# Layer 1 of a graph network: reciprocals and attention weights in PSUM, one bank for the message sums

## The chip, the cores and the metric

The kernel runs on one core of one Trainium2 chip. The metric is the device time of one execution in microseconds (us), lower is better. Times of the kernel before are the median of three executions; the rows below come from one further execution, taken by the hardware profiler.

## The reference, cut to what matters

Two graph layers run one after the other over 100,000 nodes and 50,000 edges (dst is sorted). The change lies in layer 1, which computes a softmax per destination node and per weight element, over all edges that end in this node:

```python
w_m = (efeat @ W_msg + b_msg).reshape(E, 16, 16)
w_a = (efeat @ W_attn + b_attn).reshape(E, 16, 16)
h_src = feat[src][:, :, None]
e1 = w_m * h_src
e2 = w_a * h_src
seg_max = segment_max(e2, dst)
ex = exp(e2 - seg_max[dst])
denom = segment_sum(ex, dst)
attn = ex / denom[dst]
ft = segment_sum(e1 * attn, dst)
return ft.sum(axis=1)
```

## The kernel before, in words

Edges are cut into 392 tiles of 128 edges, one edge per partition. Layer 0 comes first (to about 800 us of the span), a stage over the nodes follows, then layer 1 from about 910 us to 1970 us, and last a stage that adds the rows at tile borders and writes the output. The change touches layer 1 alone.

Layer 1 works in **slots** of two tiles (a [128, 512] block of f32: two tiles of 16x16 weights). Four slots make a **chunk** of eight tiles, which is the size of one set of loads, of one set of 8 gathers and of one set of 8 scatters; there are 49 chunks and 196 slots. Every engine has its own function `slot(i, k)`, and `run_slots` calls it for slots 0 to 15 written out, then in a hardware loop of 8 slots (two chunks) per turn, then for the last slots written out. The order on each engine is the order of the statements in `slot`; semaphores alone tie the engines. In slot k, in this order (k-2 means the block that entered two slots earlier):

- **PE** (TensorE): edge weights of block k, first tile (L894, "A"); transposes of the running maxima of k-2 (L906); edge weights, second tile (L894); transposes of the attention scores of k-1 (L917); the sums of the exponentials per segment of k-4 into bank 5 (L925, "D"); the subtraction of the maximum for k-2 into bank 4 (L936, L939, "B"; in slots with k % 4 == 2 only L936); the sums of the weighted messages of k-5 into bank 6 or 7 (L947, "F"). F takes banks 6 and 7 in turn and waits for the copy-out of the block two before it.
- **ACT** (ScalarE): copy of the transposed maxima of k-2 (L1159); logarithm of the sums D of k-4 from bank 5 to `lnd` (L1165); exp of its negative into `Rd`, the reciprocal (L1167); copy of the sums F of k-6 to `asum` (L1173, semaphore `l1_ac`); a mask (L1179); exponentials of k-2 (L1190, or L1187 where VectorE did the subtraction) and a copy to `dd` (L1192).
- **DVE** (VectorE): edge weights times gathered node rows, first tile of k (L1675); attention weight times message of k-5 (L1683, called wv below: `at` times `En`); second tile (L1675); running maxima of k-1 (L1700); attention weights of k-4 (L1722, called at below: `ex` times `Rd`); the reduction of `asum` of k-6 (L1728). The work of normalising the next chunk's node rows lies between, and in the first slot of a chunk the mask "same segment" (L1662) stands at the end.
- **POOL** (GpSimd) does nothing but issue indirect DMAs: 8 gathers of node rows (L711) for a later chunk, then 8 scatters of results (L721) of an earlier one, in turn.
- **SP** issues the other DMAs: the border rows of each slot, and in the second slot of each chunk the loads for the next chunk (L591, L593, L594), after that slot's border rows.

The waits around the change: D waits until the logarithm of the block before has read bank 5 (`l1_ln`). The logarithm waits for `at` of two blocks before, since it is followed by the exp into `Rd[q]`. L1728 of a chunk's first block waits until the scatters of two chunks before have landed (`l1_put`), as it overwrites their source. L594's load must have landed before A of the next chunk's first slot.

Of the kernel before, what the change touches and what calls it, by code (L numbers as in the profile page):

```python
# [8 lines left out]
ALU = mybir.AluOpType  # L9
# [5 lines left out]
C = 16  # L15
# [63 lines left out]
def gnn_kernel(nc, x, src_cols, dst, dst_cols, dst_after, dst_rows, count, ends, end_cols, ea16T, ea8T, W1, b1, W2, b2, root8, bias8, ln_w,  # L79
# [11 lines left out]
    with ExitStack() as ctx:  # L91
# [136 lines left out]
        dd = [carve(P, 2 * W).rearrange("p (t w) -> p t w", t=2) for _ in range(2)]  # L228
        ex = [carve(P, 2 * W).rearrange("p (t w) -> p t w", t=2) for _ in range(2)]
        lnd = [carve(P, 2 * W).rearrange("p (t w) -> p t w", t=2) for _ in range(2)]  # L230
        Rd = [carve(P, 2 * W).rearrange("p (t w) -> p t w", t=2) for _ in range(2)]
        at = carve(P, 2 * W).rearrange("p (t w) -> p t w", t=2)
        wv = [carve(P, 2 * W).rearrange("p (t w) -> p t w", t=2) for _ in range(2)]
        asum = [carve(P, 2 * W) for _ in range(2)]
        fts = [carve(P, CT * C).rearrange("p (t c) -> p t c", t=CT) for _ in range(2)]


# [518 lines left out]
        def _(pe):  # L756
# [140 lines left out]
            def slot(i, k):  # L897
                if valid(i, k):
                    edge_weights(i, k, 0)
                if valid(i, k - 2):  # L900
                    n, q = 8 * i + k - 2, k % 2
                    pe.wait_ge(l1_M, n + 1)
                    wait_pos(pe, l1_MTc, n)
                    for t in range(2):
                        for h in range(2):
                            ins = pe.transpose(bank[3][0:P, (2 * t + h) * 128:(2 * t + h + 1) * 128],  # L906
                                               Mx[q][:, h, t * P:(t + 1) * P], ident_sb[:, :])
                    ins.then_inc(l1_MT, 1)
                if valid(i, k):
                    edge_weights(i, k, 1)  # L910
                if valid(i, k - 1):
                    n = 8 * i + k - 1
                    pe.wait_ge(l1_e, 2 * n + 2)
                    wait_pos(pe, l1_M, n)
                    for t in range(2):
                        for h in range(2):
                            ins = pe.transpose(bank[2][:, (2 * h + t) * P:(2 * h + t + 1) * P],  # L917
                                               En[(k - 1) % 8][:, t, 1, h * 128:(h + 1) * 128], ident_sb[0:P, 0:P])
                    ins.then_inc(l1_T, 1)
                if valid(i, k - 4):  # L920
                    n, q, b, s = 8 * i + k - 4, k % 2, ((k - 4) % 8) // 4, k % 4
                    pe.wait_ge(l1_ex, n + 1)
                    wait_pos(pe, l1_ln, n)
                    for t in range(2):
                        ins = pe.matmul(bank[5][0:P, t * W:(t + 1) * W], Sm[b][:, 2 * s + t, :], ex[q][:, t, :],  # L925
                                        start=True, stop=True)
                    ins.then_inc(l1_D, 1)
                if valid(i, k - 2):
                    n, q, b, s = 8 * i + k - 2, k % 2, ((k - 2) % 8) // 4, (k - 2) % 4
                    pe.wait_ge(l1_MTc, n + 1)  # L930
                    wait_pos(pe, l1_ex, n)
                    wait_pos(pe, l1_d, n)
                    pe.wait_ge(l1_L, n + 1)
                    alone = k % 4 in DVE_SUB
                    for t in range(2):
                        ins = pe.matmul(bank[4][0:P, t * W:(t + 1) * W], Lm[b][:, 2 * s + t, :], MT[q][:, t, :],  # L936
                                        start=True, stop=alone)
                        if not alone:
                            ins = pe.matmul(bank[4][0:P, t * W:(t + 1) * W], ident_sb[0:P, 0:P],  # L939
                                            En[(k - 2) % 8][:, t, 1, :], start=False, stop=True)  # L940
                    ins.then_inc(l1_B, 1)
                if valid(i, k - 5):
                    n, q, b, s = 8 * i + k - 5, (k - 5) % 2, ((k - 5) % 8) // 4, (k - 5) % 4
                    pe.wait_ge(l1_w, n + 1)
                    wait_pos(pe, l1_ac, n - 1)
                    for t in range(2):
                        ins = pe.matmul(bank[6 + q][0:P, t * W:(t + 1) * W], Sm[b][:, 2 * s + t, :], wv[q][:, t, :],  # L947
                                        start=True, stop=True)
                    ins.then_inc(l1_F, 1)

# [20 lines left out]
        def _(act):  # L971
# [182 lines left out]
            def slot(i, k):  # L1154
                if valid(i, k - 2):
                    n, q = 8 * i + k - 2, k % 2
                    act.wait_ge(l1_MT, n + 1)
                    wait_pos(act, l1_B, n - 1)
                    nc.scalar.activation(MT[q], both(bank[3][0:P, :]), ACT.Copy, scale=-1.0).then_inc(l1_MTc, 1)  # L1159
                if valid(i, k - 4):  # L1160
                    n, q = 8 * i + k - 4, k % 2
                    act.wait_ge(l1_D, n + 1)
                    wait_pos(act, l1_rowl[q], 8 * (n - k % 2))
                    wait_pos(act, l1_at, n - 1)
                    nc.scalar.activation(lnd[q], both(bank[5][0:P, :]), ACT.Ln).then_inc(l1_ln, 1)  # L1165
                    act.wait_ge(l1_ln, n + 1)
                    nc.scalar.activation(Rd[q], lnd[q], ACT.Exp, scale=-1.0).then_inc(l1_R, 1)  # L1167
                if valid(i, k - 6):
                    n, q = 8 * i + k - 6, (k - 6) % 2
                    act.wait_ge(l1_F, n + 1)  # L1170
                    wait_pos(act, l1_rowa[q], 8 * (n - (k - 6) % 2))
                    wait_pos(act, l1_Fc, n - 1)
                    nc.scalar.activation(asum[q], bank[6 + q][0:P, :], ACT.Copy).then_inc(l1_ac, 1)  # L1173
                if valid(i, k - 1):
                    n, b, s = 8 * i + k - 1, ((k - 1) % 8) // 4, (k - 1) % 4
                    act.wait_ge(l1_S, 2 * i + (k - 1) // 4 + 1)
                    wait_pos(act, l1_B, n - 7)
                    for t in range(2 * s, 2 * s + 2):
                        ins = nc.scalar.activation(Lm[b][:, t, :], Sm[b][:, t, :], ACT.Copy,  # L1179
                                                   scale=dc1[b][:, 1, t:t + 1])  # L1180
                    ins.then_inc(l1_L, 1)
                if valid(i, k - 2):
                    n, q = 8 * i + k - 2, k % 2
                    wait_pos(act, l1_at, n - 1)
                    if k % 4 in DVE_SUB:
                        act.wait_ge(l1_d, n + 1)
                        nc.scalar.activation(ex[q], dd[q], ACT.Exp).then_inc(l1_ex, 1)  # L1187
                    else:
                        act.wait_ge(l1_B, n + 1)
                        nc.scalar.activation(ex[q], both(bank[4][0:P, :]), ACT.Exp).then_inc(l1_ex, 1)  # L1190
                        wait_pos(act, l1_rowd[q], 16 * (n - k % 2))
                        nc.scalar.activation(dd[q], both(bank[4][0:P, :]), ACT.Copy).then_inc(l1_d, 1)  # L1192
                if k % 4 == 1 and valid(i, k + 3):
                    rows_squared(i, k // 4 + 1)
                if k % 4 == 2 and valid(i, k + 2):
                    rows_rstd(i, k // 4 + 1)
# [20 lines left out]
        def _(dve):  # L1217
# [448 lines left out]
            def slot(i, k):  # L1666
# [5 lines left out]
                for t in range(2):  # L1672
                    if valid(i, k):
                        dve.wait_ge(l1_A, 2 * n + t + 1)
                        V.tensor_tensor(En[k % 8][:, t, :, :].rearrange("p m (o i) -> p m o i", i=C),  # L1675
                                        bank[t][0:P, :].rearrange("p (m o i) -> p m o i", m=2, i=C),
                                        h1[b][:, 2 * s + t, :].rearrange("p (m o i) -> p m o i", m=1, o=1)
                                        .broadcast_to([P, 2, C, C]), ALU.mult).then_inc(l1_e, 1)
                    n5, q5 = 8 * i + k - 5, (k - 5) % 2
                    if t == 0 and valid(i, k - 5):  # L1680
                        dve.wait_ge(l1_at, n5 + 1)
                        wait_pos(dve, l1_F, n5 - 1)
                        V.tensor_tensor(wv[q5], at, En[(k - 5) % 8][:, :, 0, :], ALU.mult).then_inc(l1_w, 1)  # L1683
                if k % 4 == 1 and valid(i, k - 9):
                    c, b = 2 * i + (k - 9) // 4, ((k - 9) % 8) // 4
                    wait_pos(dve, l1_put[b], 128 * (i + (k - 9) // 8))
# [31 lines left out]
                if valid(i, k - 4):  # L1718
                    n, q = 8 * i + k - 4, k % 2
                    dve.wait_ge(l1_R, n + 1)  # L1720
                    wait_pos(dve, l1_w, n)
                    V.tensor_tensor(at, ex[q], Rd[q], ALU.mult).then_inc(l1_at, 1)  # L1722
                if valid(i, k - 6):
                    n, b, s, q = 8 * i + k - 6, ((k - 6) % 8) // 4, (k - 6) % 4, k % 2
                    dve.wait_ge(l1_ac, n + 1)
# [123 lines left out]
```

## Time and profile before

| what | value |
|---|---|
| median of 3 executions | 2063.95 us (2063.92 to 2067.76) |
| the profiled execution | 2072.52 us, its span 2070.4 us |
| PE, busy share of the span | 78% |
| DVE | 85% |
| ACT | 56% |
| POOL | 59% |
| granted TensorE clock, mean | 0.929 of full speed |

Shares are averages over the whole span, in which POOL has nothing to do for about 100 us between the layers and for 65 us at the end. A stretch within layer 1 has to be read by itself.

### The profile page before, as it was taken

What the parts mean: (1) busy time and instruction counts of PE and PEld (TensorE: products, weight loads), DVE (VectorE), ACT (ScalarE), POOL (GpSimd) and SP (SyncE); (2) the same over time, 40 slices, a digit from 0 to 9 for tenths busy, and PEclk for the clock granted to TensorE, in tenths of its full rate; (3) what the DMA queues carried; (4) which work ended last, traced back from release to release, by engine and by line L of the source; (5) the groups of instructions that cost most, each with busy time, mean ns of one, the idle gap of its engine ahead of it and who ended that gap; (6) DMA issues with size and microseconds to landing.
All of it is one profiled execution on the core that took longest, in us unless ns stands there. A gap on an engine that the chain in (4) does not pass through costs nothing.

```text
span 2070.4 us, 39049 instructions
## 1 busy us (share of the span) xinstructions
PE 1619.2 (78%) x7733; PEld 1194.6 (58%) x7733; DVE 1759.0 (85%) x3495; ACT 1154.5 (56%) x2603; POOL 1214.9 (59%) x1196
## 2 busy tenths in 40 slices
PE   2688888888888757539989898988989898898911
PEld 1455555555555455317777776777777677777711
DVE  5888888888888849849989999999999999999852
ACT  1434444444444455117767777777777777777720
POOL 6555565655556000044777777777777777777531
PEclk9889999999999978869999999999999999999955
DMA  6533333333333252542222222222222222222165
GB/s 197 178 75 72 75 76 78 72 75 77 75 77 74 61 144 64 141 118 55 74 62 56 80 56 81 57 69 68 60 78 57 81 57 74 64 61 78 33 157 156
DMA packets 287575, 173.11 MB, mean 84 GB/s; under 512 B 103618, under 2 KB 269406, under 8 KB 287384
## 3 DMA queue, kind: packets, MB, share of 16 engines
q1 hardware_dynamic: 230100, 143.95, 24.5%
q0 software_dynamic: 38240, 9.70, 4.9%
q10 hardware_dynamic: 19142, 18.56, 2.7%
q14 instruction: 76, 0.62, 0.1%
q8 instruction: 17, 0.28, 0.1%
HBM read 104.85 MB, written 68.07 MB: 84 GB/s over the span
## 4 chain that ended last, share of the span: by engine, by line
PE 28%; DVE 21%; DMA 15%; issue 13%; ACT 8%; SPq 8%; POOL 6%; ACTq 1%; DVEq 1%; POOLq 0%
DMA arena<-in_dst_dram 9%; PE psum L766 8%; PE psum L786 4%; PE psum L776 3%; ACT arena L1005 3%; POOL ft_tab L721 3%; SPq L591 2%; DMA out_dram<-arena 2%; POOL arena L711 2%; DVE arena L1675 2%; DVE arena L1700 2%; DVE arena L1722 2%; SPq L621 2%; DVE arena L1683 2%; PE psum L925 1%
## 5 line engine op out<-in xcount | busy, mean ns | idle before, releaser
L711 POOL DMA_INDIRECT arena<-x_tab,arena x392 | 380.5, 971 | 311.8 <-DMA arena<-in_src_cols_dram 193.4
L680 POOL DMA_INDIRECT arena<-in_x_dram,arena x392 | 391.9, 1000 | 277.8 <-DMA arena<-in_x_dram 154.3
L721 POOL DMA_INDIRECT ft_tab<-arena x392 | 425.5, 1086 | 132.2 <-issue 112.1
L1675 DVE TENSOR_TENSOR arena<-psum,arena 128x512 f32<-128x512 f32 x392 | 268.5, 686 | 28.3 <-PE psum L894 23.0
L936 PE MATMUL psum<-arena 128*128 128x256 f32 x784 | 236.0, 393 | 41.3 <-ACT arena L1159 41.1
L766 PE MATMUL psum<-w_sb,arena 128*128 128x256 f32 x784 | 230.5, 445 | 34.7 <-ACT arena L997 28.5
L1700 DVE TENSOR_TENSOR_SCAN arena<-arena,psum 128x256 f32<-128x256 f32 x392 | 246.6, 672 | 0.2 <-PE psum L917 0.2
L894 PE MATMUL psum<-wstack,arena 99*128 99x512 bf16 x392 | 151.5, 387 | 85.5 <-DMA arena<-in_dst_dram 76.7
L766 PEld LDWEIGHTS psum<-w_sb,arena 128*128 128x128 f32 x784 | 166.4, 224 | 86.3 <-ACT arena L997 30.1
L947 PE MATMUL psum<-arena 128*128 128x256 f32 x784 | 201.4, 379 | 2.3 <-DVE arena L1683 2.3
L925 PE MATMUL psum<-arena 128*128 128x256 f32 x784 | 202.1, 380 | 0.0
L936 PEld LDWEIGHTS psum<-arena 128*128 128x128 f32 x784 | 140.9, 190 | 96.2 <-ACT arena L1159 81.0
L939 PE MATMUL psum<-arena,ident_sb 128*128 128x256 f32 x588 | 174.9, 379 | 0.0
L1359 DVE TENSOR_TENSOR arena<-psum,arena 128x512 f32<-128x512 f32 x196 | 134.6, 687 | 44.3 <-PE psum L766 41.3
L1165 ACT ACTIVATE arena<-psum 128x512 f32<-128x512 f32 x196 | 117.0, 597 | 87.5 <-PE psum L925 86.1
L997 ACT ACTIVATE arena<-psum,b_sb 64x512 f32<-64x512 f32 x98 | 61.5, 676 | 186.9 <-PE psum L786 186.8
L947 PEld LDWEIGHTS psum<-arena 128*128 128x128 f32 x784 | 148.7, 190 | 23.3 <-DVE arena L1683 3.1
L1728 DVE TENSOR_REDUCE arena<-arena 128x32 f32<-128x512 f32 x196 | 133.6, 681 | 30.3 <-DMA ft_tab<-arena 29.3
L1190 ACT ACTIVATE arena<-psum 128x512 f32<-128x512 f32 x147 | 87.3, 594 | 121.7 <-DVE arena L1722 120.0
L1722 DVE TENSOR_TENSOR arena<-arena 128x512 f32<-128x512 f32 x196 | 134.4, 686 | 9.2 <-ACT arena L1167 8.5
L925 PEld LDWEIGHTS psum<-arena 128*128 128x128 f32 x784 | 134.0, 191 | 10.5 <-issue 0.3
L1407 DVE SCALAR_TENSOR_TENSOR arena<-arena,psum 128x136 f32<-128x136 f32 x391 | 136.4, 349 | 3.1 <-PE psum L776 1.4
(201 smaller groups left out, 3359.5 us busy)
## 6 DMA issues: line engine op xcount, KB each, us to landing
agg_tab<-arena SPq DMA_DIRECT2D x392, 68.0 KB
arena<-flag_tab SPq DMA_DIRECT2D x49, 512.0 KB
arena<-in_dst_dram SPq DMA_DIRECT2D x49, 512.0 KB
row_tab<-arena SPq DMA_DIRECT2D x784, 4.0 KB
agg_tab<-arena ACTq DMA_DIRECT2D x4, 1666.0 KB
arena<-agg_tab SPq DMA_DIRECT2D x8, 816.0 KB, 4.9
arena<-in_x_dram SPq DMA_DIRECT2D x50, 128.0 KB, 2.2
arena<-in_x_dram,arena POOLq DMA_INDIRECT x392
```

The lines of the kernel that those rows point to most:

```text
L680: pool.indirect_dma_start(out=xin[q][:, b, t, :], out_offset=None, in_=x, in_offset=bass.IndirectOffsetOnAxis(ap=src0[q][:, b * CT + t:b * ...
L711: pool.indirect_dma_start(out=rows1[b][:, t, :], out_offset=None, in_=x1_tab, in_offset=bass.IndirectOffsetOnAxis(ap=src1[b][:, t:t + 1], ...
L721: pool.indirect_dma_start(out=ft_tab, out_offset=bass.IndirectOffsetOnAxis(ap=sc1[b][:, t:t + 1], axis=0), in_=fts[b][:, t, :], in_offset= ...
L766: ins = pe.matmul(bank[s % 2][0:P, k * W:(k + 1) * W], hid[b][:, t * P:(t + 1) * P], w2_sb[:, :], start=True, stop=True)
L894: pe.matmul(bank[t][0:P, :], stk[b][:, (2 * s + t) * P:(2 * s + t + 1) * P], wstack[:, :], start=True, stop=True).then_inc(l1_A, 1)
L925: ins = pe.matmul(bank[5][0:P, t * W:(t + 1) * W], Sm[b][:, 2 * s + t, :], ex[q][:, t, :], start=True, stop=True)
L936: ins = pe.matmul(bank[4][0:P, t * W:(t + 1) * W], Lm[b][:, 2 * s + t, :], MT[q][:, t, :], start=True, stop=alone)
L939: ins = pe.matmul(bank[4][0:P, t * W:(t + 1) * W], ident_sb[0:P, 0:P], En[(k - 2) % 8][:, t, 1, :], start=False, stop=True)
L947: ins = pe.matmul(bank[6 + q][0:P, t * W:(t + 1) * W], Sm[b][:, 2 * s + t, :], wv[q][:, t, :], start=True, stop=True)
L1675: V.tensor_tensor(En[k % 8][:, t, :, :].rearrange("p m (o i) -> p m o i", i=C), bank[t][0:P, :].rearrange("p (m o i) -> p m o i", m=2, i=C ...
L1700: ins = V.tensor_tensor_scan(Mx[q][:, h, :], flg[b][:, 2 * s * P:(2 * s + 2) * P], bank[2][:, h * 2 * P:(h + 1) * 2 * P], 0.0, ALU.min, AL ...
L1722: V.tensor_tensor(at, ex[q], Rd[q], ALU.mult).then_inc(l1_at, 1)
```

## The change

Three things are done in layer 1. The reciprocal (exp at L1167) is written back into bank 5 in place of the sums, not into an SBUF tile. The attention weights (L1722) are read from there and written to bank 7, and L1683 reads them from bank 7; both VectorE instructions so read one operand from SBUF and one from PSUM, where both came from SBUF. The message sums F, which had banks 6 and 7 in turn, have bank 6 alone.

The waits follow: D now waits until `at` of the block before has read bank 5 (`l1_at`, n), not only its logarithm. F now waits for the copy-out of the block directly before it (`l1_ac`, n in place of n - 1). The logarithm's wait for `l1_at` is gone. No instruction is added, removed or moved on any engine. The freed SBUF is not used (one line keeps the place of the tiles behind it high enough for another stage's tiles).

```diff
@@ tiles of layer 1
-        Rd = [carve(P, 2 * W).rearrange("p (t w) -> p t w", t=2) for _ in range(2)]
-        at = carve(P, 2 * W).rearrange("p (t w) -> p t w", t=2)
         wv = [carve(P, 2 * W).rearrange("p (t w) -> p t w", t=2) for _ in range(2)]
         asum = [carve(P, 2 * W) for _ in range(2)]
+        place[0] = max(place[0], base1 + 20 * ENDS + 2 * EG * C + 3 * NN * C)
@@ TensorE, slot
                     pe.wait_ge(l1_ex, n + 1)
-                    wait_pos(pe, l1_ln, n)
+                    wait_pos(pe, l1_at, n)
                     for t in range(2):
                         ins = pe.matmul(bank[5][0:P, t * W:(t + 1) * W], Sm[b][:, 2 * s + t, :], ex[q][:, t, :],
...
                     pe.wait_ge(l1_w, n + 1)
-                    wait_pos(pe, l1_ac, n - 1)
+                    wait_pos(pe, l1_ac, n)
                     for t in range(2):
-                        ins = pe.matmul(bank[6 + q][0:P, t * W:(t + 1) * W], Sm[b][:, 2 * s + t, :], wv[q][:, t, :],
+                        ins = pe.matmul(bank[6][0:P, t * W:(t + 1) * W], Sm[b][:, 2 * s + t, :], wv[q][:, t, :],
@@ ScalarE, slot
-                    wait_pos(act, l1_at, n - 1)
                     nc.scalar.activation(lnd[q], both(bank[5][0:P, :]), ACT.Ln).then_inc(l1_ln, 1)
                     act.wait_ge(l1_ln, n + 1)
-                    nc.scalar.activation(Rd[q], lnd[q], ACT.Exp, scale=-1.0).then_inc(l1_R, 1)
+                    nc.scalar.activation(both(bank[5][0:P, :]), lnd[q], ACT.Exp, scale=-1.0).then_inc(l1_R, 1)
...
-                    nc.scalar.activation(asum[q], bank[6 + q][0:P, :], ACT.Copy).then_inc(l1_ac, 1)
+                    nc.scalar.activation(asum[q], bank[6][0:P, :], ACT.Copy).then_inc(l1_ac, 1)
@@ VectorE, slot
-                        V.tensor_tensor(wv[q5], at, En[(k - 5) % 8][:, :, 0, :], ALU.mult).then_inc(l1_w, 1)
+                        V.tensor_tensor(wv[q5], both(bank[7][0:P, :]), En[(k - 5) % 8][:, :, 0, :], ALU.mult).then_inc(l1_w, 1)
...
-                    V.tensor_tensor(at, ex[q], Rd[q], ALU.mult).then_inc(l1_at, 1)
+                    V.tensor_tensor(both(bank[7][0:P, :]), ex[q], both(bank[5][0:P, :]), ALU.mult).then_inc(l1_at, 1)
```

## Rows read from the trace of the kernel before

**Rows 1.** Groups of instructions, POOL, 1086 to 1895 us: count, busy us, mean ns, idle before.
```profile
L721 POOL DMA_INDIRECT ft_tab<-arena x305 | 333.2, 1092 | 92.9 <-issue 86.9 <-DMA arena<-in_src_cols_dram 6.1
L711 POOL DMA_INDIRECT arena<-x_tab,arena x304 | 291.4, 959 | 92.8 <-issue 91.5 <-DVE arena L1728 1.2
```

**Rows 2.** The same view and stretch, VectorE.
```profile
L1675 DVE TENSOR_TENSOR arena<-psum,arena 128x512 f32<-128x512 f32 x304 | 208.4, 686 | 19.1 <-PE psum L894 15.6 <-DVE arena L1657 2.8 <-issue 0.6
...
L1728 DVE TENSOR_REDUCE arena<-arena 128x32 f32<-128x512 f32 x153 | 104.3, 681 | 28.2 <-DMA ft_tab<-arena 28.2
```

**Rows 3.** Timeline, L1662 at a chunk's start: start us, us; seven, then 38 cycles.
```profile
937.33 1.22 DVE L1662 TENSOR_TENSOR arena<-arena 128x1024 f32<-128x1024 int32 x1
...
1086.07 1.22 DVE L1662 TENSOR_TENSOR arena<-arena 128x1024 f32<-128x1024 int32 x1
...
1894.71 1.23 DVE L1662 TENSOR_TENSOR arena<-arena 128x1024 f32<-128x1024 int32 x1
```

**Rows 4.** Timeline of one chunk, four of POOL's scatters.
```profile
1108.19 1.40 POOL L721 DMA_INDIRECT ft_tab<-arena  x1 [0.30 <-issue]
1109.89 0.97 POOL L721 DMA_INDIRECT ft_tab<-arena  x1 [0.31 <-issue]
...
1112.45 1.17 POOL L721 DMA_INDIRECT ft_tab<-arena  x1 [0.30 <-DMA arena<-in_src_cols_dram]
1113.92 1.49 POOL L721 DMA_INDIRECT ft_tab<-arena  x1 [0.30 <-issue]
```

**Rows 5.** The same chunk, what VectorE ran when those scatters started.
```profile
1107.53 1.22 DVE L1662 TENSOR_TENSOR arena<-arena 128x1024 f32<-128x1024 int32 x1
...
1109.86 0.69 DVE L1675 TENSOR_TENSOR arena<-psum,arena 128x512 f32<-128x512 f32 x1
...
1112.08 0.69 DVE L1722 TENSOR_TENSOR arena<-arena 128x512 f32<-128x512 f32 x1
...
1113.87 0.69 DVE L1683 TENSOR_TENSOR arena<-arena 128x512 f32<-128x512 f32 x1
```

**Rows 6.** Timeline, a chunk's first slot: A, D, F, next slot's A on PE; ACT; DVE.
```profile
1102.51 0.39 PE L894 MATMUL psum<-wstack,arena 99*128 99x512 bf16 x1 [1.74 <-DMA arena<-in_dst_dram]
...
1103.83 1.03 PE L925 MATMUL psum<-arena 128*128 128x256 f32 x4
...
1105.03 0.60 ACT L1165 ACTIVATE arena<-psum 128x512 f32<-128x512 f32 x1 [1.06 <-PE psum L925]
...
1106.20 0.58 ACT L1173 ACTIVATE arena<-psum 128x512 f32<-128x512 f32 x1
...
1106.32 0.69 DVE L1722 TENSOR_TENSOR arena<-arena 128x512 f32<-128x512 f32 x1 [0.32 <-ACT arena L1167]
1106.42 1.03 PE L947 MATMUL psum<-arena 128*128 128x256 f32 x4
...
1107.29 0.38 PE L894 MATMUL psum<-wstack,arena 99*128 99x512 bf16 x1
```

**Rows 7.** Timeline, D and logarithm in the second slot; a released B before F, third slot.
```profile
1108.60 1.03 PE L925 MATMUL psum<-arena 128*128 128x256 f32 x4
...
1109.67 0.60 ACT L1165 ACTIVATE arena<-psum 128x512 f32<-128x512 f32 x1 [0.85 <-PE psum L925]
...
1113.97 0.60 ACT L1159 ACTIVATE arena<-psum 128x512 f32<-128x512 f32 x1
...
1114.62 1.13 PE L936 MATMUL psum<-arena 128*128 128x256 f32 x4 [0.22 <-ACT arena L1159]
...
1115.59 1.03 PE L947 MATMUL psum<-arena 128*128 128x256 f32 x4
```

**Rows 8.** Timeline, the load for the next chunk and that chunk's first A.
```profile
1118.06 0.38 SPq L594 DMA_DIRECT2D arena<-in_dst_dram  x1
...
1123.52 0.39 PE L894 MATMUL psum<-wstack,arena 99*128 99x512 bf16 x1 [1.30 <-DMA arena<-in_dst_dram]
```

**Rows 9.** Who waited for whom, 1086 to 1895 us: total us, times, longest.
```profile
PE psum L894 <- DMA arena<-in_dst_dram: 51.3, 38, 1.9
```

## The prediction

> **What bounds the kernel now.** The busy shares of the page come first, and they mislead: VectorE leads with 85%, POOL shows 59%. The change touches layer 1 alone, so I took a stretch out of its middle, 1086 to 1895 us, and read the groups of each engine there. POOL has 305 scatters and 304 gathers, busy 333.2 and 291.4 us, with 92.9 and 92.8 us of idle time before them, nearly all of it "issue", which is 0.30 us ahead of every one [rows 1]. Sum: 810 of 809 us. POOL is full from end to end. The reader is to see that idle time in equal pieces of 0.30 us is no slack: nothing is waited for in it. VectorE, with the higher share, has 28.2 us of waits of its reduction L1728 for scatters to land, 38 of them, one in each chunk, which is POOL pushing back, and 19.1 us before L1675 [rows 2]. One chunk takes (1894.71 - 1086.07) / 38 = 21.28 us [rows 3], and POOL's own time for it is 8 x (1.092 + 0.304) + 8 x (0.959 + 0.304) = 21.27 us [rows 1]. So POOL's issue of 16 indirect DMAs sets the pace. Without the scatter wait VectorE would need 21.28 - 28.2/38 = 20.5 us for a chunk [rows 2].
>
> Next, why a scatter takes 1.09 us in the mean. In one chunk's timeline one takes 0.97 us, others 1.17, 1.40 and 1.49 [rows 4]. Laid beside VectorE, the 1.49 began 0.05 us after L1683 did, and 1.49 - 0.97 = 0.52 is about the rest of that instruction; the 1.17 began within L1722; the 1.40 within L1662. The 0.97 began as L1675 did, which runs as long but takes one operand from PSUM [rows 4, 5]. The three that stretch a scatter all read both operands from SBUF. I take this as the mechanism: a two-SBUF-operand instruction of VectorE holds POOL up until it ends.
>
> **What each part does.** *Operands to PSUM.* L1722 and L1683 now have one SBUF operand each and become like L1675. Scatters stretched by them drop to 0.97; those met by L1662 stay. With all scatters at 0.97, POOL's chunk is 8 x 1.27 + 8 x 1.26 = 20.3 us; if the one in each chunk that meets L1662 keeps up to 0.43 us (1.40 - 0.97), 20.7. I take 20.4, as a scatter meets L1662 less hard than this on many turns. POOL ceases to be the bound by 0.6 to 1.0 us a chunk, and that alone would be worth 38 x 0.9 = 34 us. The rest of the sum is about what is late next.
>
> *The instructions' own time.* The at product (L1722) reads and writes PSUM now; 0.69 us with both operands in SBUF against 0.69 with one in PSUM (L1675) [rows 5]: I take zero for reading. Writing PSUM from VectorE, and from ScalarE's exp, has no row. As bounds I take -0.05 and +0.05 us for each instruction, the spread between ScalarE's PSUM readers (0.58 to 0.60) and VectorE's rows (0.69) being no wider than twice that [rows 5, 6]; zero in the sum, nearest to the rows of equal shape. The page "VectorE: DVE Perf Modes" of the Trainium skill, in its errata section, charges VectorE 120 cycles with a PSUM source against 58 with an SBUF source at 0.96 GHz, 65 ns more, which speaks against this change; the rows of 0.69 and 0.69 do not show it for this shape. By that page's rule the eight changed instructions of a chunk would cost VectorE 0.5 us more, an estimate that I use for nothing below.
>
> *D waits for at of the block before.* In the first slot at starts 3.81 us after the slot's first A and ends at 4.50 (1106.32 + 0.69 - 1102.51), while the next slot's D starts 6.09 after it (1108.60) [rows 6, 7]: 1.6 us of slack. In other slots VectorE runs later by up to 0.9 us; still covered. Cost nothing. If the cover went, B, F and the next A on PE would queue behind D.
>
> *F waits for the copy-out of the block directly before.* This is the costly part. The copy L1173 in a slot comes after the logarithm and the exp, and they wait for D of the same slot. Today F started at 1106.42 while that copy ran from 1106.20 to 1106.78 [rows 6]. From now on each slot closes a ring over PE and ACT: D to logarithm 1.20 us (1103.83 to 1105.03), logarithm to copy 1.17 (the exp lies in it), copy 0.58 [rows 6], release 0.05 (L1159 ends at 1114.57, L936 starts at 1114.62), from a released pair of matmuls to the next group 0.97 (1114.62 to 1115.59) [rows 7], and from A to D 1.32 (1102.51 to 1103.83) [rows 6]. Sum 5.29. The second slot has 1.07 instead of 1.20 (1108.60 to 1109.67) [rows 7]: 5.16. Now a slot takes 4.78 on PE (1102.51 to 1107.29) [rows 6], and PE has room. Four slots of the ring make 20.6 to 21.2 us; I take 20.9. Behind a waiting F stand the next slot's A, transposes and D; VectorE waits for these A, up to 0.15 us in the third and fourth slot, which fits in 21.28 - 20.5.
>
> *The next bound: the load of the next chunk.* L594 is issued 10.53 us after L1662's start (1118.06 - 1107.53), and A of the next chunk starts 5.46 later when it has landed (1123.52) [rows 5, 8]. From such an A to at are 3.81 us (the ring's first half: D, logarithm, exp), from at to L1662 another 1.21 (1106.32 to 1107.53) [rows 5, 6]. 10.53 + 5.46 + 5.02 = 21.01 us, and back at the start. This ring stands today too, 0.2 us below POOL's. PE's wait for the load is 1.30 in this chunk and 51.3/38 = 1.35 in the mean [rows 8, 9], so its mean is 21.06. Nothing in the change shortens it: the issue follows the second slot's border rows, which follow at there, which VectorE reaches as before.
>
> **The sum.** Three rings at 20.4 (POOL), 20.9 (PE and ACT) and 21.06 (load), with landings that scatter. The largest wins, plus a little where a late landing or a slow slot pushes: 21.14 us a chunk. 38 chunks x (21.14 - 21.28) = -5.3 us. Before 1086 us POOL did not bind: seven chunks took (1086.07 - 937.33) / 7 = 21.25, [rows 3], one of them held by a late load; without it they lie near 20.8, below the two rings that come, and I put 7 x 0.3 = +2 us. The last slots, where D to F is all that runs, +0.3. Sum -3 us. The profiled execution took 2072.52 us; by its own terms 2069.5 should come. It stands 8.6 us above the median of the three, which I don't explain by the change; against the median the forecast is 2061 us, a gain of 0.15%; 0.2% (4 us) is about what a measurement of this kernel can tell from no change.
>
> **The rivals.**
> - *The load ring is softer than I think*, since its transfers share the queues' time with POOL's and might land earlier once POOL is no longer full, or the exp writes PSUM faster. Then PE and ACT (20.6 to 20.9) or VectorE (20.5) set the pace: 38 x 0.4 to 0.7 = 15 to 27 us, 2037 to 2049. For it: VectorE's own 20.5. Against it: the issue at 10.53 is tied to VectorE, not to POOL.
> - *The one bank for F becomes the bound* and the kernel gets slower. It decides once a slot's ring exceeds 21.28 / 4 = 5.32 us, 0.03 above my first slot's value. Were each slot at 5.45 (the logarithm 0.16 later behind ACT's own work), a chunk would take 21.8 and 45 chunks 23 us more: 2085. At 5.38, 2073. For it: my terms come from slots where nothing else was late. Against it: the second slot's 1.07. The Trainium skill, "Perfetto Trace Analysis", section Matmuls, asks that independent matmul groups rotate through PSUM banks so that the copy-out of one overlaps the next; this ring is that rule's case.
> - *PSUM operands cost VectorE more.* At 0.05 us for each of the eight instructions, VectorE goes to 20.9 and, with at in the load ring, that ring to about 21.25: 2063 to 2068.
> - *The contention does not leave* (the shared resource is the instruction's length, not its operands). POOL stays at 21.28 and the F ring hides below it: 2064 to 2067. Against it: the 0.97 beside L1675.
>
> **Numbers.** Load ring as forecast, 2054 to 2066: 0.41, about half of it beyond 0.2%. Softer ring: 0.27. One bank as the bound: 0.22. Costlier operands: 0.06. Contention stays: 0.04. Faster by over 0.2% 0.20 + 0.27 = 0.47; slower 0.22 + 0.04 + 0.02 = 0.28; the rest, 0.25, within 0.2%. The range, 2040 to 2081, leaves out the softer ring's far end and the bank ring's.
>
> **What would show it.** Scatters' mean falls from 1.092 to below 1.02 us, with stretched ones beside L1662 alone; POOL waits for something other than issue; L1728's 28.2 us of waits vanish; PE's L947 shows a new wait for ACT L1173; PE's wait for the load shrinks from 51.3 us to below 15; L1662 comes each 21.1 us. I am wrong if the interval lies beyond 20.9 to 21.3, if L925 waits for L1722, or if L1722's or L1683's mean moves by over 0.05 us.

## The result, and the profile after

The changed kernel is slower: 2075.76 us (median of 7, 2072.13 to 2083.46) against 2067.55 us for the kernel before (median of 7 on the same chips, 2063.92 to 2071.77). The ratio is 1.0038, 95% interval 1.0023 to 1.0054. A gain of 0.15% was forecast. On another chip the ratio came out as 1.0083 (below).

The profiled execution took 2072.13 us, the fastest of the seven, and its span of 2070.3 us is that of the profile before, 2070.4, which had been slower than every one of its own timed runs. So these two profiles show where time moved, not how much was lost. First the waits of all engines from 1086 to 1895 us (total us, times, longest):

```profile
PE psum L946 <- ACT arena L1171: 66.7, 152, 1.1
...
DVE arena L1660 <- PE psum L946: 17.2, 39, 0.5
...
PE psum L893 <- DMA arena<-in_dst_dram: 2.3, 6, 0.7
```

F (now L946) waits for the copy-out in 152 of the 153 slots, 0.44 us each. PE's wait for the load, 51.3 us before [rows 9], has gone down to 2.3. Not foreseen is the second line: the mask L1660 (L1662 before), which never waited, now waits for F once in each chunk, 0.44 us. The groups of POOL and VectorE in the same stretch:

```profile
L720 POOL DMA_INDIRECT ft_tab<-arena x308 | 324.1, 1052 | 93.8 <-issue 89.0 <-DMA arena<-in_src_cols_dram 4.9
L710 POOL DMA_INDIRECT arena<-x_tab,arena x304 | 289.6, 953 | 101.9 <-issue 98.8 <-DMA arena<-in_src_cols_dram 3.2
```
```profile
L1720 DVE TENSOR_TENSOR psum<-arena,psum 128x512 f32<-128x512 f32 x153 | 105.5, 690 | 5.4 <-ACT psum L1165 5.0
L1681 DVE TENSOR_TENSOR arena<-psum,arena 128x512 f32<-128x512 f32 x153 | 104.1, 680 | 0.0
L1726 DVE TENSOR_REDUCE arena<-arena 128x32 f32<-128x512 f32 x152 | 103.1, 678 | 0.0
L1660 DVE TENSOR_TENSOR arena<-arena 128x1024 f32<-128x1024 int32 x39 | 47.9, 1227 | 17.2 <-PE psum L946 17.2
```

Scatters fell from 1092 to 1052 ns, and the reduction's 28.2 us of waits for them [rows 2] are gone. The moved operands cost VectorE nothing: 690 ns for at and 680 for wv in the mean, 685 and 683 in the same stretch of the kernel before. The chunk's pace and the end of the layer, as L1660's starts (the first two are 38 chunks apart) and the last reduction:

```profile
1084.84 1.23 DVE L1660 TENSOR_TENSOR arena<-arena 128x1024 f32<-128x1024 int32 x1 [0.42 <-PE psum L946]
...
1890.19 1.23 DVE L1660 TENSOR_TENSOR arena<-arena 128x1024 f32<-128x1024 int32 x1 [0.48 <-PE psum L946]
...
1931.86 1.22 DVE L1660 TENSOR_TENSOR arena<-arena 128x1024 f32<-128x1024 int32 x1 [0.48 <-PE psum L946]
...
1966.86 0.69 DVE L1726 TENSOR_REDUCE arena<-arena 128x32 f32<-128x512 f32 x1 [1.12 <-ACT arena L1171]
```

A chunk takes 805.35 / 38 = 21.19 us in this execution (21.14 forecast). The first of these starts comes 1.2 us earlier than the 1086.07 of [rows 3], where a loss of 2 us had been forecast. From the last mask to the last reduction pass 35.0 us; in the kernel before these were

```profile
1936.69 1.22 DVE L1662 TENSOR_TENSOR arena<-arena 128x1024 f32<-128x1024 int32 x1
...
1966.87 0.69 DVE L1728 TENSOR_REDUCE arena<-arena 128x32 f32<-128x512 f32 x1 [0.93 <-ACT arena L1173]
```

30.2 us. Layer 1 reached its last chunk 4.8 us earlier and lost all of it in the slots after it, where D to F is all that runs; 0.3 us had been set for that.

What bounds this execution is read from the chain of work that ended last. From 1086 to 1870 us it spends 9.5% in the copy-out L1171, 9.1% in the logarithm L1163 and 55% on PE, and only 4.8% in the load: it runs mostly along the ring from D over the logarithm, the exp and the copy-out to F.

### The profile page after: what moved, and what is told of

Same layout as the page of the kernel before. It is cut to its first block, busy times and chain, and to the rows that moved or that the text cites. A ratio compares the mean times of both kernels' runs of the same rounds, so it can differ in the third digit from the quotient of the medians.

```text
span 2070.3 us, 38987 instructions
## 1 busy us (share of the span) xinstructions
PE 1634.4 (79%) x7733; PEld 1185.8 (57%) x7733; DVE 1757.2 (85%) x3495; ACT 1161.3 (56%) x2603; POOL 1193.9 (58%) x1196
## 4 chain that ended last, share of the span: by engine, by line
PE 49%; ACT 15%; DVE 14%; issue 10%; DMA 7%; SPq 2%; POOL 1%; ACTq 1%; DVEq 0%; POOLq 0%
PE psum L946 9%; PE psum L765 8%; PE psum L924 7%; ACT arena L1171 5%; ACT arena L1163 5%; PE psum L785 4%; PE psum L893 4%; PE psum L905 4%; PE psum L916 3%; PE psum L775 3%; ACT arena L1004 3%; DMA arena<-in_dst_dram 3%; DMA out_dram<-arena 2%; PE psum L819 1%; DVE arena L1349 1%
## 5 line engine op out<-in xcount | busy, mean ns | idle before, releaser
L710 POOL DMA_INDIRECT arena<-x_tab,arena x392 | 373.3, 952 | 325.6 <-DMA arena<-in_src_cols_dram 199.5
L720 POOL DMA_INDIRECT ft_tab<-arena x392 | 408.4, 1042 | 141.3 <-issue 113.0
L946 PE MATMUL psum<-arena 128*128 128x256 f32 x784 | 216.4, 398 | 87.6 <-ACT arena L1171 87.3
L946 PEld LDWEIGHTS psum<-arena 128*128 128x128 f32 x784 | 132.9, 189 | 171.0 <-issue 147.3
L1163 ACT ACTIVATE arena<-psum 128x512 f32<-128x512 f32 x196 | 117.0, 597 | 156.0 <-PE psum L924 156.0
L924 PE MATMUL psum<-arena 128*128 128x256 f32 x784 | 201.7, 380 | 0.0
L935 PEld LDWEIGHTS psum<-arena 128*128 128x128 f32 x784 | 145.3, 190 | 27.2 <-ACT arena L1158 9.4
L1720 DVE TENSOR_TENSOR psum<-arena,psum 128x512 f32<-128x512 f32 x196 | 135.3, 690 | 14.6 <-ACT psum L1165 13.7
L1158 ACT ACTIVATE arena<-psum 128x512 f32<-128x512 f32 x196 | 117.1, 597 | 49.9 <-PE psum L905 49.9
L924 PEld LDWEIGHTS psum<-arena 128*128 128x128 f32 x784 | 133.7, 190 | 10.2
```

What stands on the lines that cost most here:

```text
L710: pool.indirect_dma_start(out=rows1[b][:, t, :], out_offset=None, in_=x1_tab, in_offset=bass.IndirectOffsetOnAxis(ap=src1[b][:, t:t + 1], ...
L720: pool.indirect_dma_start(out=ft_tab, out_offset=bass.IndirectOffsetOnAxis(ap=sc1[b][:, t:t + 1], axis=0), in_=fts[b][:, t, :], in_offset= ...
L946: ins = pe.matmul(bank[6][0:P, t * W:(t + 1) * W], Sm[b][:, 2 * s + t, :], wv[q][:, t, :], start=True, stop=True)
```

## Experiments

There were fourteen runs, of which e1, e9 and e12 are the changed kernel itself; e1 to e4 and e9 to e11 ran on one chip, e5 to e8 on a second, e12 to e14 on a third. Every ratio is to the kernel before on the same chip, with its 95% interval. "Chunk" is the mean over the same 38 chunks as above. Line numbers shift by a few between the kernels: the mask is L1659, L1660, L1661, L1662 or L1666, and F's wait for the copy-out names L1170, L1171 or L1177.

**e1, the changed kernel again.**

> The changed kernel once more, on the chip of the runs beside it, with the span and the granted clock of each execution. Theory A (the ring D, logarithm, exp, copy-out, F sets the pace and lengthens the last slots): 5 to 12 us slower than before, chunks of 21.1 to 21.3 us against 21.28, the last slots about 5 us longer. Theory B (the loss lies in executions in which TensorE's granted clock is lower than in the profiled one): the median's clock is lower than the kernel before's by 0.005 or more, and time and clock go together over the executions. If both kernels show the same clocks, B falls.

2091.86 us, ratio 1.0083 (1.0069 to 1.0097); chunk 21.55 us:

```profile
1087.52 1.23 DVE L1660 TENSOR_TENSOR arena<-arena 128x1024 f32<-128x1024 int32 x1 [0.42 <-PE psum L946]
...
1906.26 1.24 DVE L1660 TENSOR_TENSOR arena<-arena 128x1024 f32<-128x1024 int32 x1 [0.48 <-PE psum L946]
```

Granted clocks were 0.926 to 0.929 in all six executions, as high as in the fast first profile: theory B is out as the cause. (The clock does move the time a little: of the kernel before on this chip, eight executions at 0.917 to 0.920 took 2076.0 us in the mean, seven at 0.926 to 0.929 took 2072.7.) Loss and pace are larger than theory A had. The waits of this run, 1086 to 1870 us, show that PE again waits for the load:

```profile
DVE arena L1660 <- PE psum L946: 16.6, 37, 0.5
PE psum L893 <- DMA arena<-in_dst_dram: 12.8, 25, 0.9
```

**e2, one bank alone** (operands in SBUF as before).

```diff
-                    wait_pos(pe, l1_ac, n - 1)
+                    wait_pos(pe, l1_ac, n)
-                        ins = pe.matmul(bank[6 + q][0:P, t * W:(t + 1) * W], ...
+                        ins = pe.matmul(bank[6][0:P, t * W:(t + 1) * W], ...
-                    nc.scalar.activation(asum[q], bank[6 + q][0:P, :], ACT.Copy).then_inc(l1_ac, 1)
+                    nc.scalar.activation(asum[q], bank[6][0:P, :], ACT.Copy).then_inc(l1_ac, 1)
```

> The kernel before with one edit: the message sums have bank 6 alone. Theory A: POOL stays full at 21.28 us a chunk and hides most of the ring (21.16), but the last slots and the first chunks, where POOL does not bind, lose 5 to 8 us: 2070 to 2078 against 2067 before. The scatters keep their mean of 1.09 us. Rival (the loss comes from the PSUM operands): no change from before, within 2 us.

2098.38 us, 1.0120 (1.0101 to 1.0138); chunk 21.70. The bank makes all of the loss: 24.7 us on this chip, where theory A had 5 to 8. Both of its expectations on POOL fell: the scatters' mean rose to 1147 ns and POOL stayed full at that pace.

```profile
L721 POOL DMA_INDIRECT ft_tab<-arena x289 | 331.6, 1147 | 88.1 <-issue 83.2 <-DMA arena<-in_src_cols_dram 4.9
```

Part of it comes by POOL, which is full: in this run the mask waits for the late F in 28 of 37 chunks, and the scatter that begins within the mask takes 1.58 us in the mean (38 of them), against 1.18 in the kernel before.

**e3, the reciprocal alone in PSUM.**

```diff
-                    wait_pos(pe, l1_ln, n)
+                    wait_pos(pe, l1_at, n)
-                    wait_pos(act, l1_at, n - 1)
-                    nc.scalar.activation(Rd[q], lnd[q], ACT.Exp, scale=-1.0).then_inc(l1_R, 1)
+                    nc.scalar.activation(both(bank[5][0:P, :]), lnd[q], ACT.Exp, scale=-1.0).then_inc(l1_R, 1)
-                    V.tensor_tensor(at, ex[q], Rd[q], ALU.mult).then_inc(l1_at, 1)
+                    V.tensor_tensor(at, ex[q], both(bank[5][0:P, :]), ALU.mult).then_inc(l1_at, 1)
```

> The kernel before with only the reciprocal in bank 5; attention weights stay in SBUF, the sums keep two banks. L1722 has one SBUF operand, L1683 still two. Theory A (two SBUF operands hold POOL up; the one bank is what costs): scatters that meet L1722 fall from 1.17 to 0.97, those that meet L1683 stay at 1.2 to 1.5, scatters' mean 1.05 to 1.07; POOL's chunk 21.0, the load ring then about 21.06, so 5 to 10 us faster than before. Rival (PSUM operands or the new wait of D cost by themselves): same or slower than before.

2065.47 us, 0.9956 (0.9939 to 0.9973), 8 us faster; chunk 21.19. Sorted over the timeline from 1100 to 1900 us, scatters that began within L1721 (at) now take 0.97 us in the mean (70 of them, none above 0.98; in the kernel before 42, at 1.15); those within L1682 (wv, two SBUF operands) still reach 1.49.

**e4, copy-out ahead of the logarithm**, in the changed kernel.

```diff
 # ScalarE, slot
+                if valid(i, k - 6):
+                    ...
+                    nc.scalar.activation(asum[q], bank[6][0:P, :], ACT.Copy).then_inc(l1_ac, 1)
                 if valid(i, k - 4):
                     ...
                     nc.scalar.activation(both(bank[5][0:P, :]), lnd[q], ACT.Exp, scale=-1.0).then_inc(l1_R, 1)
-                if valid(i, k - 6):
-                    ...
-                    nc.scalar.activation(asum[q], bank[6][0:P, :], ACT.Copy).then_inc(l1_ac, 1)
```

> The changed kernel with one edit: ScalarE copies the sums of the block out before its logarithm, not after the exp, so that F finds its one bank free. Theory A: no wait of F for the copy-out, the ring is gone, the last slots are as short as before; the load ring at 21.06 or below is next, so 8 to 14 us faster than before and 16 to 22 faster than the changed kernel. Rival (the PSUM operands or the one bank's order cost in another way): stays at the changed kernel's time within 3 us.

2067.43 us, 0.9963 (0.9950 to 0.9976); chunk 21.11; neither F nor the mask waits. The same change of operands and bank, 24 us faster than e1: one bank is no loss where the copy-out comes in time. In its place PE waits for the load in all 37 chunks:

```profile
PE psum L893 <- DMA arena<-in_dst_dram: 52.5, 37, 2.0
```

**e5 to e8.** The load ring is counted from one start of the mask to the next, and the mask now waits 0.45 us: that is theory C, a new term in this ring. Two edits were put on both kernels: the copy-out first, as in e4, and the loads first, on SP:

```diff
             def slot(i, k):
+                if k % 4 == 1 and valid(i, k + 3):
+                    load1(i, k + 3)
                 if valid(i, k - 6):
...
-                if k % 4 == 1 and valid(i, k + 3):
-                    load1(i, k + 3)
```

e5 is the changed kernel with it:

> The changed kernel with one edit: SP issues the next chunk's loads ahead of the second slot's border rows, not behind them. Theory C (what costs on this change is the load ring: the mask L1662 waits 0.45 us for the late F, and the load's issue hangs on that slot): loads land well before PE needs them, chunks fall to the PE and ACT ring's 21.1 to 21.2 us, 12 to 20 us faster than the changed kernel beside it in the last call, so 0 to 5 us slower than before (the last slots still lose about 5). Rival A (the F ring itself is what costs): the changed kernel's time, 15 or more above before.

2062.07 us, 0.9957 (0.9943 to 0.9972); chunk 20.97. PE no longer waits for a load, and the mask waits in 19 of 37 chunks only:

```profile
PE psum L945 <- ACT arena L1170: 64.1, 149, 1.1
...
DVE arena L1659 <- PE psum L945: 8.6, 19, 0.5
```

F still waits in every slot, 64.1 us in all, and the kernel is 9 us (0.4%) faster than before, where theory C had 0 to 5 us slower. F's ring is now what binds: the chain that ended last goes round it and through no load from 1086 to 1870 us, as here:

```profile
1309.86 0.59 ACT arena L1170
1310.45 0.14 issue
1310.59 1.10 PE psum L945 x4
```

So 20.97 us is the length of F's own ring, 0.3 below the 21.28 of the kernel before. Rival A, that this ring by itself makes the loss, is out. (The changed kernel itself did not run on this chip.)

e6 is the kernel before with that edit:

> The kernel before with the same edit of SP. Both theories: POOL is full at 21.28 us a chunk, so the earlier load gives little, 0 to 6 us (chunks in which a late landing stalls PE, and the first chunks). If it gives 10 us or more, then POOL was not the bound that I took it for.

2084.27 us, 1.0053 (1.0032 to 1.0073), chunk 21.67: slower, which neither theory had. POOL is full, and its gathers, 959 ns before [rows 1], now take longer:

```profile
L720 POOL DMA_INDIRECT ft_tab<-arena x290 | 318.6, 1098 | 88.4 <-issue 88.4
L710 POOL DMA_INDIRECT arena<-x_tab,arena x288 | 290.2, 1008 | 87.8 <-issue 87.8
```

In one chunk of its timeline a gather that began within wv (L1682, 1309.80) takes 1.10 us and one within at (L1721, 1312.50) 1.16, the one between them 0.94:

```profile
1310.20 1.10 POOL L710 DMA_INDIRECT arena<-x_tab,arena  x1 [0.30 <-issue]
1311.60 0.94 POOL L710 DMA_INDIRECT arena<-x_tab,arena  x1 [0.30 <-issue]
1312.85 1.16 POOL L710 DMA_INDIRECT arena<-x_tab,arena  x1 [0.30 <-issue]
```

Where POOL is the bound, its DMAs and VectorE's instructions can settle into a fixed phase (in the second half of this layer the chunks alternate between about 21.6 and 21.9 us), and an edit elsewhere can settle them into a worse one. It does not in every execution: two of the ten took 2070.7 and 2071.5 us, as long as the kernel before.

e7, both edits on the changed kernel:

> The changed kernel with both edits: copy-out ahead of the logarithm and loads ahead of the border rows. Theory C: both rings are gone and POOL is the bound again, at about 20.8 us a chunk (scatters' mean 1.04), with waits of the reduction for the scatters' landing: 18 to 26 us faster than before. Rival (PSUM operands or the bank give a cost of their own): less than 10 us.

2059.77 us, 0.9948 (0.9934 to 0.9963), 11 us faster, where 18 to 26 were expected; chunk 21.03. POOL is the bound again (the reduction waits for scatters in 35 chunks), but at 1063 ns a scatter, not 1040.

e8, the copy-out moved in the kernel before:

> The kernel before (two banks, SBUF operands) with only the copy-out moved ahead of the logarithm. Theory C: nothing waits for that copy, so within 3 us of before; POOL full at 21.28. Rival (the moved copy is a gain by itself): 5 us or more faster.

2068.05 us, 0.9986 (0.9975 to 0.9997), 3 us faster; chunk 21.23. The moved copy by itself is hardly worth anything.

**e9 to e11.** If the mask's wait were the whole matter, moving the mask should mend it:

```diff
+                if valid(i, k) and k % 4 == 1:
+                    same_segment(i, k // 4)
                 if k % 4 == 1 and valid(i, k - 9):
...
-                if valid(i, k) and k % 4 == 0:
-                    same_segment(i, k // 4)
```

e9, the changed kernel beside it:

> The changed kernel, on the same chip as the two runs beside it, as their measure: 6 to 20 us slower than before, the mask L1660 waiting 0.4 to 0.5 us for F in every chunk.

2092.18 us, 1.0075 (1.0056 to 1.0094); chunk 21.57.

> The changed kernel with the mask moved behind the two products of the chunk's second slot, where F has long been done; one bank, its ring and the loads stay as they are. Theory C (the mask's 0.45 us wait for the late F lies in the load ring and is most of the loss): no wait of the mask, chunks at 21.1 to 21.2 us, at least 8 us faster than the changed kernel beside it and within 6 us of before. Rival A (the ring D to F is itself longer than 21.28 us a chunk in the timed executions): less than 4 us faster than the changed kernel.

e10: 2100.38 us, 1.0113 (1.0092 to 1.0133); chunk 21.72. The mask waits no more and the kernel is 8 us slower than e9. Theory C, as stated, fell. The timeline of the first slot's end shows why:

```profile
1307.86 1.13 PE L946 MATMUL psum<-arena 128*128 128x256 f32 x4 [0.19 <-ACT arena L1171]
...
1308.83 0.38 PE L893 MATMUL psum<-wstack,arena 99*128 99x512 bf16 x1
...
1309.24 0.69 DVE L1673 TENSOR_TENSOR arena<-psum,arena 128x512 f32<-128x512 f32 x1 [0.64 <-PE psum L893]
...
1311.05 1.22 DVE L1660 TENSOR_TENSOR arena<-arena 128x1024 f32<-128x1024 int32 x1
```

VectorE, free earlier, now waits 0.64 us for the second slot's A, which stands behind the late F on PE, and the mask's 1.22 us comes after that. From 1086 to 1870 us such waits of VectorE for A come to 49.1 us, against 28.0 in e9. The late F reaches VectorE by either door.

e11, all three edits:

> The changed kernel with the copy-out ahead of the logarithm, the loads ahead of the border rows and the mask later. POOL alone should bind, so about the time of the kernel with the first two edits: 8 to 16 us faster than before. Where the mask meets other scatters or gathers, POOL's chunk moves by 0.1 to 0.3 us either way; if the time moves by more than 10 us against the two-edit kernel, the mask's place mattered in a way that neither ring explains.

2058.31 us, 0.9909 (0.9890 to 0.9928), 18 us faster than before (8 to 16 expected); chunk 21.01, POOL full.

**e12 to e14.** Theory D: a late F costs in the first slot of a chunk, since the load ring goes through it, and not in the other three. The diff of e4, with `k % 4 == 0 and` ahead of `valid(i, k - 6)` where it stands early and `k % 4 != 0 and` where it stands late (e13), or the two exchanged (e14).

> The changed kernel as the measure for the two beside it: 15 to 20 us slower than before if the loads land as late as in the last two calls, 5 to 12 if as early as in the first profile.

e12: 2075.63 us, 1.0030 (1.0020 to 1.0041); chunk 21.21.

> The changed kernel with the copy-out ahead of the logarithm in the first slot of each chunk alone; in the other three it stays behind the exp. Theory D (the late F costs where it lies in the load ring, which passes the first slot by the mask L1660 and by the second slot's A, so moving the mask only changed the door): no wait of the mask, second slot's A early, chunks near the load ring's 21.06 to 21.2 us; at least 12 us faster than the changed kernel beside it. Rival A (the ring D to F over all four slots costs): a quarter of the recovery, 3 to 6 us.

e13: 2052.08 us, 0.9912 (0.9895 to 0.9929), 23.6 us faster than e12; chunk 20.72 (21.06 to 21.2 expected), though F waits in the other three slots:

```profile
1081.75 1.23 DVE L1666 TENSOR_TENSOR arena<-arena 128x1024 f32<-128x1024 int32 x1
...
1869.20 1.22 DVE L1666 TENSOR_TENSOR arena<-arena 128x1024 f32<-128x1024 int32 x1
```
```profile
PE psum L946 <- ACT arena L1177: 57.7, 113, 1.1
```

These waits are not free here. The chain that ended last passes through some 70 of the copy-outs (L1177 has 5.4% of 1086 to 1870 us), as in

```profile
1313.09 0.59 ACT arena L1177
1313.68 0.14 issue
1313.82 1.10 PE psum L946 x4
```

and through some 11 loads (7.4%): F's ring and the load ring are about equally long in e13, and the edit shortened both.

> The counterpart: copy-out first in the second, third and fourth slot, behind the exp in the first. Theory D: the mask still waits about 0.45 us, the load ring stays at 21.5 us, so no more than 6 us faster than the changed kernel (mostly from the last slots). Rival A: three quarters of the recovery, 12 us or more.

e14: 2070.25 us, 1.0010 (0.9999 to 1.0021), 5.4 us faster than e12; chunk 21.22. F waits in the first slot alone, the mask waits as ever, and PE waits for every load:

```profile
PE psum L893 <- DMA arena<-in_dst_dram: 38.8, 37, 1.4
...
DVE arena L1666 <- PE psum L946: 16.4, 37, 0.5
...
PE psum L946 <- ACT arena L1177: 8.5, 36, 0.3
```

Theory D is borne out on both sides, as to where the late F costs. e14 takes the waits of three slots in four out of e12, and the chunk stays at 21.2 us; e13 takes out the wait of the first slot alone (0.24 us in the mean in e14), and the chunk falls by 0.5.

## Why the prediction was wrong, step by step

- **POOL is the bound before: right, with the load ring close behind.** The chain that ended last in the kernel before spends 16.3% of 1086 to 1870 us in loads. e6 and e8 leave POOL full, their chains lie almost wholly on POOL, and their time follows its pace.
- **Two SBUF operands of VectorE hold POOL up; with one they do not: right.** e3 takes it apart instruction by instruction. The Trainium skill, "SBUF — State Buffer", section "Who interferes with whom", states that a VectorE instruction with two SBUF inputs contends with a GpSimd instruction that reads SBUF. The traces agree: a scatter that began within wv took up to 1.49 us [rows 4], and at most 1.00 after the change.
- **POOL's new chunk, 20.4 us: mis-sized.** Scatters at 1052 ns (953 for gathers, 0.304 issue) make 8 x 1.356 + 8 x 1.257 = 20.9. Those that begin within the mask stretch by more than the 0.43 us that I had allowed, to 1.58 us in the mean and up to 1.99 in this execution. In both profiles nearly every one of them takes 0.97 us and what is left of the mask, less 0.13; in the mean it began 0.88 us into the mask before, and begins 0.46 us into it now that F holds the mask up. POOL did not bind the changed kernel until e7.
- **The operands cost VectorE nothing, and D's new wait costs nothing: right.** L924 never waits for L1720 in the profile after (in e3 D waited for at once, 1.3 us).
- **The ring of F, 20.6 to 21.2 us, taken at 20.9: right.** It is 20.97 in e5, where nothing else is on the chain. From F to F the four slots take 5.22, 5.29, 5.21 and 5.24 us there; in the profile after the last of the four, in which A may wait for the load, takes 5.48, and in e1 5.82.
- **What stands behind the waiting F: the step that failed.** I named the next slot's A, transposes and D, and up to 0.15 us of VectorE waiting for A, with room to spare. I left out that the mask L1662 waits for `l1_F`, for the F of its own slot, the last to read what the mask overwrites, and that it stands in the load ring, in the very term "from at to L1662 another 1.21". With the late F it is 1.7, and the ring 0.5 us longer. The four terms of this ring, as means over the 37 to 39 chunks of each timeline (they add up to the chunk):

| run | mask to load's issue | issue to A | A to at | at to mask | chunk |
|---|---|---|---|---|---|
| before | 10.53 | 5.51 | 4.04 | 1.19 | 21.28 |
| e4, first chip, F in time | 10.54 | 5.57 | 3.75 | 1.25 | 21.11 |
| e1, first chip, F late | 10.54 | 5.52 | 3.76 | 1.73 | 21.55 |
| e13, third chip, F in time | 10.52 | 5.19 | 3.75 | 1.25 | 20.72 |
| e14, third chip, F late | 10.54 | 5.19 | 3.76 | 1.73 | 21.22 |
| profile after | 10.54 | 5.17 | 3.76 | 1.72 | 21.19 |

"Load's issue" is L594 (L593), "A" the first one of the next chunk; F in time or late is meant for the first slot of a chunk. The late F adds 0.48 us to the last term, on both chips, and changes the others by 0.05 at most; the chunk grows by 0.44 and 0.50, 17 to 19 us over 38 chunks. The mask is one of two doors; by the other, the second slot's A, the price is a little higher (e10).
- **The chunk of 21.14 us: near the 21.19 by luck.** Against my sum the last term came out 0.5 us longer, for a reason that I had not seen, and the load's term 0.34 us shorter, which I had not forecast either. Where the load came as late as before (e1), the chunk was 21.55.
- **Before 1086 us, +2 us: mis-sized.** The profile after is 1.2 us ahead there.
- **The last slots, +0.3 us: mis-sized,** 4.8 us in the profile. There PE has nothing between F and D that hides the ring. With the copy-out first in three slots of four (e14) the last mask and the last reduction lie 31.6 us apart, against 35.8 in e12.
- **From the profile to the median: carried over without a reason.** From profile to profile the kernel got 0.4 us faster, from median to median 8.2 us slower. The profile before is 5 us above its median of seven, the profile after 3.6 below its own, and the load's term in the table differs between the two; the same offset for both kernels, as the forecast had it, did not hold.
- **The rival "one bank becomes the bound"** had the right part and sign, 22 in 100, but the wrong path: F's own ring stays below 5.32 us a slot (e5), and the loss came through the load ring and the last slots. The Trainium skill, "Perfetto Trace Analysis", section Matmuls, asks that independent matmul groups rotate through PSUM banks so that the copy-out of one overlaps the next. e2 agrees (2098 us with one bank against 2074), and e4 adds that an earlier copy-out gives the overlap too (2067 us with one bank).

What stays open: why the load lands later on some chips. The share of its time that POOL's queue takes for the same packets and bytes goes with it, though the loads, 49 of 512 KB, are not in that queue of 9.70 MB: 4.3 or 4.4% on the third chip and in the profile after, 5.0 to 5.2% on the other two, 4.9% in the profile before. The page's DMA section for the first profile after, and for e1:

```profile
q0 software_dynamic: 38240, 9.70, 4.3%
```
```profile
q0 software_dynamic: 38240, 9.70, 5.1%
```

With the later landing the load ring is 21.5 us and the loss 0.8%; with the earlier one it is 21.2, about as long as a chunk of the kernel before, and the loss is 0.3%, of which the last slots are the larger part. That the landing makes the difference between the chips rests on the table's second column: in e4 and e14 PE waits for every load, so that A starts as the load lands, 5.57 us after its issue in the one and 5.19 in the other. Nothing was run that changes the landing alone.

## What to carry to other kernels

Before an instruction is allowed to finish later, list every wait on its semaphore, on all engines, and see which of them lie in a ring that closes near the present pace: here a mask two engines away took 0.45 us into the ring of a prefetch, and moving that one copy in one slot of four turned 0.3% slower into 0.9% faster. The size of a wait says little of its cost: taking out F's waits in three slots of four left the pace where it was (e14), taking out the short one in the first slot won 0.5 us a chunk (e13). Once a ring is relieved the next one binds, and the waits in it begin to count. An engine that only issues DMAs and is "busy" 77% of a stretch (623.6 of 809 us; 59% of the whole span) can be full, if its idle time comes in equal pieces.

## What the runs showed of the hardware

- POOL's issue of an indirect scatter is stretched by what VectorE runs as it begins: 0.97 us beside instructions with one SBUF operand, to 1.49 beside a two-operand one of 0.69 us, to 1.99 beside one of 1.22 us. The issue is lengthened by what is left of that instruction, less 0.13 us (38 scatters within the mask before, 37 after).
- With POOL full in both, an edit of SP's order alone moved the chunk from 21.23 us (e8) to 21.67 (e6, same chip), with gathers at 1008 ns in place of 960; that the phase between POOL and VectorE does this is read from the timeline, and two of ten executions of e6 did not show the loss.
- A VectorE product writing PSUM took 690 ns against 685 for the same one between SBUF tiles; no penalty worth counting at 512 elements.
- ScalarE's reciprocal took 602 ns into PSUM, against 630 ns into SBUF before (both 128x512 f32, 1086 to 1895 us):

```profile
L1165 ACT ACTIVATE psum<-arena 128x512 f32<-128x512 f32 x153 | 92.0, 602 | 4.8
```
